# Attention logits on half and quarter rows of TensorE instead of full rows with copied queries

## What was changed

The logits of a pair become six products of 64 rows, three for each head: k_hi q_hi, k_lo q_hi, k_hi q_lo. Head 0 lies on partitions 0 to 63 and head 1 on 64 to 127, as the projection leaves them, and the two alternate. The mask rows are a product of 4 rows for each head, on partitions 0 to 3 and 32 to 35; the maximum is a product of one row for each head, on partitions 64 and 96. In a step TensorE issues the six products of pair k + 1, the two maxima of pair k and the two mask products of pair k + 1. The maxima of pair k + 1 are therefore found from `lga_done`, which the mask products now set. The copies of query rows are gone, ScalarE and VectorE split both heads in one instruction of 128 partitions, VectorE's split of pair k + 2 goes ahead of the block maxima of pair k + 1, and the keys are loaded as they are stored, in 128 partitions.

```diff
-        ka = sb("ka", [P, 2, PAIRS, T], F32R)
-        kb = sb("kb", [P, 2, PAIRS, T], F32R)
+        k_hi_s = sb("k_hi_s", [P, PAIRS, T], F32R)
+        k_lo_s = sb("k_lo_s", [P, PAIRS, T], F32R)
         vv = sb("vv", [P, H, 2, D], F32R)
         x_f = sb("x_f", [P, XT, Q], F32)
         x_hi = sb("x_hi", [P, 2, XT, Q], F32R)
         x_lo = sb("x_lo", [P, 2, XT, Q], F32R)
-        qa = sb("qa", [P, 2, 2, Q], F32R)
-        qb = sb("qb", [P, 2, 2, Q], F32R)
+        q_hi_s = sb("q_hi_s", [P, 2, Q], F32R)
+        q_lo_s = sb("q_lo_s", [P, 2, Q], F32R)
+        rows = sb("rows", [P, 2, Q], F32R)
+        row_w = sb("row_w", [P, LAYERS, T], F32R)
         probs = sb("probs", [P, 2, Q], F32)
         p_hi = sb("p_hi", [P, 2, Q], F32R)
         p_lo = sb("p_lo", [P, 2, Q], F32R)
...
                     sp.wait_ge(y_out[t], 16 * (c - NCH + 1))
                 sp.dma_start(x_f[:, t, :], src[t * P:(t + 1) * P, col:col + Q]).then_inc(x_in[t], 16)
-            def load_sup(c, buf):
+            def load_sup(c):
                 at = c % CPB * Q
-                need(sp, lga_done, 2 * (PAIRS * (c - 1) + 6 + buf) + 2)
-                sp.dma_start(qa[EXT:EXT + 4, buf, :, :].bitcast(F32),
-                             sup_d[:, at:at + Q].unsqueeze(1).to_broadcast([4, 2, Q])).then_inc(sup_in[buf], 16)
-            def load_k(c, half, dst):
+                need(sp, lga_done, 2 * PAIRS * (c - 1))
+                for to in (0, 32):
+                    sp.dma_start(rows[to:to + 4, c % 2, :].bitcast(F32), sup_d[:, at:at + Q]).then_inc(sup_in[c % 2], 16)
+            def load_k(c, half, low):
                 l, b = c // NCH, c // CPB % B
                 ms = slice(half * 4, half * 4 + 4)
...
                     sp.wait_ge(k1_out, 16 * K_STORES)
                 else:
                     sp.wait_ge(k_out, 16 * K_STORES)
-                need(sp, lg_done, 2 * (PAIRS * (c - 1) + 4 * half + 4))
-                low, done = (slice(0, HALF), ka_in) if dst is ka else (slice(HALF, D), kb_in)
-                for k_d, rows, at in ((kh_d, slice(0, D), 0), (kl_d, low, D)):
-                    sp.dma_start(dst[at:at + rows.stop - rows.start, :, ms, :].rearrange("d h m t -> d h (m t)").bitcast(F32),
-                                 k_d[l, :, b, ms, :].rearrange("(h d) m t -> d h (m t)", h=2)[rows, :, :])\
-                      .then_inc(done[half], 16)
-            def load_ext(c, half):
-                if c == 0:
-                    sp.dma_start(ka[EXT:P, :, :, :].rearrange("r h m t -> r (h m) t").bitcast(F32),
-                                 ext_d[0, :, :].unsqueeze(1).to_broadcast([R, H, T])).then_inc(ext_in[0], 16)
-                else:
-                    need(sp, lg_done, 2 * (PAIRS * (c - 1) + 4 * half + 4))
-                    for h in range(2):
-                        sp.dma_start(ka[EXT:P, h, 4 * half:4 * half + 4, :].bitcast(F32),
-                                     ext_d[1, :, :].unsqueeze(1).to_broadcast([R, 4, T])).then_inc(ext_in[half], 16)
+                need(sp, lga_done, 2 * (PAIRS * (c - 1) + 4 * half + 4))
+                to, k_d, done = (k_lo_s, kl_d, klo_in) if low else (k_hi_s, kh_d, khi_in)
+                sp.dma_start(to[:, ms, :].rearrange("p m t -> p (m t)").bitcast(F32),
+                             k_d[l, :, b, ms, :].rearrange("p m t -> p (m t)")).then_inc(done[half], 16)
+            def load_ext():
+                for to in (0, 32):
+                    sp.dma_start(row_w[to:to + 4, :, :].bitcast(F32), ext_d[:, 0:4, :].rearrange("l r t -> r l t"))\
+                      .then_inc(ext_in, 16)
             def load_v(c, half):
                 need(sp, pv_done, PAIRS * (c - 1) + 4 * half + 4)
...
             sp.wait_ge(ext_out, 16 * LAYERS)
             sp.wait_ge(sup_out, 16 * 4)
             sp.wait_ge(pool_c, POOL_CONSTS)
-            load_ext(0, 0)
-            for buf in range(2):
-                load_sup(0, buf)
+            load_ext()
+            load_sup(0)
             load_group(0)
-            def dup_q(k):
-                buf = k % 2
-                sp.wait_ge(qhi_done, 2 * k + 2)
-                need(sp, lga_done, 2 * (k - 2) + 2)
-                sp.dma_start(qa[D:EXT, buf, :, :].bitcast(F32), qa[0:HALF, buf, :, :].bitcast(F32)).then_inc(dupa_in[buf], 16)
-                need(sp, lg_done, 2 * (k - 2) + 2)
-                sp.dma_start(qb[D:EXT, buf, :, :].bitcast(F32), qa[HALF:D, buf, :, :].bitcast(F32)).then_inc(dupb_in[buf], 16)
             def max_row(k):
                 buf = k % 2
                 sp.wait_ge(mrow_done, k + 1)
                 need(sp, lg_done, 2 * (k - 2) + 2)
-                sp.dma_start(qb[EXT:EXT + 1, buf, :, :].rearrange("p h (b q) -> p (h b) q", q=32).bitcast(F32),
-                             mrow[:, buf, :].bitcast(F32)).then_inc(mrow_in[buf], 16)
+                for h in range(2):
+                    sp.dma_start(rows[64 + 32 * h:65 + 32 * h, buf, :].rearrange("p (b q) -> p b q", q=32).bitcast(F32),
+                                 mrow[16 * h:16 * h + 16, buf, :].bitcast(F32)).then_inc(mrow_in[buf], 16)
             def rows_of(n):
...
                   .then_inc(bc_in[k % BBUF], 16)
-            load_k(0, 0, ka)
-            dup_q(0)
-            load_k(0, 0, kb)
-            dup_q(1)
-            load_k(0, 1, ka)
+            for half in range(2):
+                for low in range(2):
+                    load_k(0, half, low)
             max_row(0)
-            load_k(0, 1, kb)
             for k in STEPS:
                 if k + 1 < GROUPS:
                     load_group(k + 1)
-                if ok(k + 2):
-                    dup_q(k + 2)
                 if ok(k + 1):
                     max_row(k + 1)
                 if 0 <= k - NORM + 1 < LAST - 4:
...
                 if k >= 0 and c < TOTAL - 1:
                     if s < XT:
                         load_x(c + 1, s)
-                    if s in (5, 6):
-                        load_sup(c + 1, s - 5)
+                    if s == 5:
+                        load_sup(c + 1)
                 u = k - UNIT - 1
                 if u >= 0 and u % PAIRS >= 4:
                     store_y(u)
...
                 mm.then_inc(q_done, 1)
-            def logits_a(k):
+            def logits(k):
                 c, i, buf = k // PAIRS, k % PAIRS, k % 2
                 if c % CPB == 0 and i % 4 == 0:
-                    pe.wait_ge(ka_in[i // 4], 32 * (c // CPB + 1))
-                if k == 0:
-                    pe.wait_ge(ext_in[0], 16)
-                if c == NCH and i % 4 == 0:
-                    pe.wait_ge(ext_in[i // 4], 32 if i else 48)
-                if i < 2:
-                    pe.wait_ge(sup_in[buf], 16 * (c + 1))
-                pe.wait_ge(dupa_in[buf], 16 * (k // 2 + 1))
+                    pe.wait_ge(khi_in[i // 4], 16 * (c // CPB + 1))
+                    pe.wait_ge(klo_in[i // 4], 16 * (c // CPB + 1))
                 need(pe, p_done, 2 * (k - 2) + 2)
                 need(pe, mrow_done, k)
                 if k > 2 and (k - 2) % 4 == 0:
                     pe.wait_ge(rec_done, (k - 2) // 4)
                 if k == 1:
                     pe.wait_ge(v_done, 2)
+                for n, (kk, qq, done) in enumerate(((k_hi_s, q_hi_s, qhi_done), (k_lo_s, q_hi_s, qhi_done),
+                                                    (k_hi_s, q_lo_s, qlo_done))):
+                    pe.wait_ge(done, k + 1)
+                    for h in range(2):
+                        at = slice(h * D, (h + 1) * D)
+                        pe.matmul(lg_ps[buf][h][:, :], kk[at, i, :], qq[at, buf, :], start=(n == 0), stop=False,
+                                  skip_group_check=True)
+            def mask_rows(k):
+                c, i, buf = k // PAIRS, k % PAIRS, k % 2
+                if k == 0:
+                    pe.wait_ge(ext_in, 32)
+                if i == 0:
+                    pe.wait_ge(sup_in[c % 2], 32 * (c // 2 + 1))
                 for h in range(2):
-                    pe.wait_ge(qhi_done, 2 * k + h + 1)
-                    pe.matmul(lg_ps[buf][h][:, :], ka[:, h, i, :], qa[:, buf, h, :], start=True, stop=False,
+                    at = slice(32 * h, 32 * h + 4)
+                    pe.matmul(lg_ps[buf][h][:, :], row_w[at, c // NCH, :], rows[at, c % 2, :], start=False, stop=False,
                               skip_group_check=True).then_inc(lga_done, 1)
-            def logits_b(k):
-                c, i, buf = k // PAIRS, k % PAIRS, k % 2
-                if c % CPB == 0 and i % 4 == 0:
-                    pe.wait_ge(kb_in[i // 4], 32 * (c // CPB + 1))
-                pe.wait_ge(dupb_in[buf], 16 * (k // 2 + 1))
-                pe.wait_ge(mrow_in[buf], 16 * (k // 2 + 1))
+            def max_rows(k):
+                buf = k % 2
+                pe.wait_ge(mrow_in[buf], 32 * (k // 2 + 1))
                 pe.wait_ge(mred_done, 2 * k + 2)
                 for h in range(2):
-                    pe.wait_ge(qlo_done, 2 * k + h + 1)
```

(70 more changed lines are left out.)

## The program it belongs to

```python
def layer(hidden_states, encoder_hidden_states, mask_A, mask_B, Wq, Wk, Wv, Wo, bo, token_indices_A, token_indices_B):
    q = hidden_states @ Wq                    # (2, 2048, 1024)
    k = encoder_hidden_states @ Wk            # (2, 128, 1024)
    v = encoder_hidden_states @ Wv
    # split into 16 heads of 64
    logits = jnp.einsum('bhqd,bhkd->bhqk', q, k) * 64 ** -0.5
    col_bias = zeros((HW, T))
    col_bias = col_bias.at[:, token_indices_A].set((-20.0 * (1.0 - mask_A))[:, None])
    col_bias = col_bias.at[:, token_indices_B].set((-20.0 * (1.0 - mask_B))[:, None])
    probs = jax.nn.softmax(logits + col_bias, axis=-1)
    out = jnp.einsum('bhqk,bhkd->bhqd', probs, v)
    return merge_heads(out) @ Wo + bo + hidden_states

x = layer(x, ctx, fk1, fk0, *weights_0)
x = layer(x, ctx, fk1, fk0, *weights_1)
```

## The kernel as it stood

| | |
|---|---|
| time, median of 3 runs | 1072.9 us (1072.16 to 1076.16) |
| time of the profiled execution | 1072.86 us |
| its span | 1071.1 us |
| TensorE matmul busy | 1049.3 us, 98%, 4960 matmuls |
| TensorE weight load busy | 867.1 us, 81%, 4960 loads |
| VectorE busy | 876.3 us, 82% |
| ScalarE busy | 742.5 us, 69% |
| GpSimd busy | 732.3 us, 68% |
| DMA | 165.36 MB in 101646 packets, mean 154 GB/s |
| granted TensorE clock | 1.0 |

### One profiled run, no edit

The page is one execution under the profiler, slowest core; times in us unless marked ns, Lnnn a source line. Parts: engine busy times, 40 slices in busy tenths (PEclk is TensorE's granted clock), DMA queues, the critical chain, the costliest instruction groups (busy, mean ns, idle before and its releaser), DMA issues.

```text
span 1071.1 us, 17626 instructions
## 1 busy us (share of the span) xinstructions
PE 1049.3 (98%) x4960; PEld 867.1 (81%) x4960; DVE 876.3 (82%) x1425; ACT 742.5 (69%) x1290; POOL 732.3 (68%) x579
## 2 busy tenths in 40 slices
PE   6999999999999999999999999999999999999998
PEld 6889977888888888888887888888787788888867
DVE  8768779988888888889997998888787788888873
ACT  5556768776776767677776877776767667777661
POOL 2012459787777868687776868687776768687673
PEclk9999999999999999999999999999999999999999
DMA  7966655363646544354747564453647554353542
GB/s 291 330 208 190 198 161 180 110 172 83 168 125 187 145 134 134 105 171 113 219 118 217 160 176 127 112 152 83 180 114 199 120 142 130 110 156 82 145 127 99
DMA packets 101646, 165.36 MB, mean 154 GB/s; under 512 B 34192, under 2 KB 40496, under 8 KB 100400
## 3 DMA queue, kind: packets, MB, share of 16 engines
q1 hardware_dynamic: 101216, 164.22, 53.0%
q10 hardware_dynamic: 336, 0.02, 0.0%
HBM read 103.83 MB, written 26.28 MB: 121 GB/s over the span
## 4 chain that ended last, share of the span: by engine, by line
PE 93%; DMA 2%; POOL 1%; SPq 1%; DVE 1%; issue 1%; ACT 1%; POOLq 0%; DVEq 0%
PE bank L626 31%; PE bank L551 31%; PE bank L610 10%; PE bank L575 5%; PE bank L588 5%; PE bank L682 2%; DMA qa<-qa 2%; PE bank L667 2%; PE bank L664 2%; PE bank L690 2%; PE bank L598 1%; POOL p_lo L1146 1%; SPq L460 0%; PE bank L618 0%; ACT qa L747 0%
## 5 line engine op out<-in xcount | busy, mean ns | idle before, releaser
L1146 POOL TENSOR_TENSOR p_lo<-probs,p_hi 128x512 fp32r<-128x512 f32 x256 | 326.0, 1294 | 122.4 <-ACT p_hi L831 122.3
L747 ACT CAST qa<-bank 64x512 fp32r<-64x512 f32 x256 | 148.9, 582 | 239.2 <-PE bank L551 234.3
L1126 POOL TENSOR_TENSOR o_f<-o_f,bc 128x512 f32<-128x512 f32 x128 | 165.7, 1295 | 173.0 <-DMA bc<-rows_d 172.8
L955 DVE TRANSPOSE_TENSOR_REDUCE mred<-bank 128x16 f32<-128x512 f32 x256 | 167.8, 693 | 85.4 <-PE bank L575 85.2
L626 PE MATMUL bank<-o_hi,wo_hi 128*128 128x512 f32 x512 | 210.2, 411 | 0.0
L626 PE MATMUL bank<-o_lo,wo_hi 128*128 128x512 f32 x512 | 200.2, 391 | 0.0
L626 PE MATMUL bank<-o_hi,wo_lo 128*128 128x512 f32 x512 | 200.1, 391 | 0.0
L947 DVE TENSOR_TENSOR qb<-bank,qa 64x512 fp32r<-64x512 f32 x256 | 171.1, 669 | 8.6 <-ACT qa L747 4.6
L1053 DVE TENSOR_TENSOR o_f<-bank,o_f 64x512 f32<-64x512 f32 x256 | 169.6, 662 | 5.4 <-ACT o_f L838 1.4
L1133 POOL TENSOR_TENSOR o_lo<-o_f,o_hi 128x512 fp32r<-128x512 f32 x124 | 164.2, 1324 | 8.6 <-ACT o_hi L849 4.7
L1039 DVE TRANSPOSE_TENSOR_REDUCE dsum<-probs 128x16 f32<-128x512 f32 x256 | 162.5, 667 | 0.4 <-ACT probs L824 0.4
(11 more groups left out here) (130 smaller groups left out, 1521.3 us busy)
## 6 DMA issues: line engine op xcount, KB each, us to landing
bc<-rows_d SPq DMA_DIRECT2D x128, 256.0 KB
qa<-qa SPq DMA_DIRECT2D x128, 128.0 KB, 2.4
qb<-qa SPq DMA_DIRECT2D x128, 128.0 KB, 2.4
x_f<-x_d SPq DMA_DIRECT2D x36, 256.0 KB, 4.3
x_f<-xT SPq DMA_DIRECT2D x32, 256.0 KB, 4.2
res<-xT SPq DMA_DIRECT2D x32, 256.0 KB, 4.4
x_d<-res SPq DMA_DIRECT2D x32, 256.0 KB, 4.5
res<-x_d SPq DMA_DIRECT2D x28, 256.0 KB, 4.3
```

What stands on the lines that cost most here:

```text
L747: nc.scalar.copy(qa[0:D, buf, h, :], q_bank(k)[h * D:(h + 1) * D, :]).then_inc(qhi_done, 1)
L955: nc.vector.tensor_reduce(mred[:, buf, 16 * h:16 * h + 16], lg_ps[buf][h][:, :].rearrange("p (b q) -> p b q", q=32), AX_X, ALU.max, apply_ ...
L1126: nc.gpsimd.tensor_tensor(o_f[:, k % OBUF, :], o_f[:, k % OBUF, :], bc[:, k % BBUF, :], ALU.mult).then_inc(on_done, 1)
L1146: nc.gpsimd.tensor_tensor(p_lo[:, h, :], probs[:, h, :], p_hi[:, h, :], ALU.subtract).then_inc(plo_done, 1)
```

## Timing with the edit

Run time went up by 7.2%.

| | before | after |
|---|---|---|
| time, median | 1072.68 us (1072.16 to 1076.16, 4 runs) | 1150.17 us (1149.28 to 1152.58, 4 runs) |
| span of the profiled execution | 1071.1 us | 1149.1 us |
| ratio after to before | | 1.0719, 95% interval 1.0690 to 1.0747 |

The account below looks back on a forecast made before the run. TensorE was taken to bound the kernel. Weight loads and changes of row division together add about 0.18 us in each of 128 pairs, +23 us, less some 3 us of waits: 1093 us, range 1068 to 1165.

Parts of the forecast that it names:

- the two terms of the loss: On TensorE, per pair: ten weight loads add 0.1 to 0.25 us, three changes of row division 0.05 to 0.1 us.
- TensorE bounds the kernel, the rest lies beside it: From 400 to 650 us TensorE is busy 248.23 of 250 us; only its own instructions count, not copies, splits or key loads.
- The waits: Waits on TensorE from work beside its path fit into its idle time, about 5 us; some 3 us would go.
- The ten logits products of a pair make four turns: Per pair on TensorE, products on separate rows overlap: three turns and one turn, 0.91 us as before, nothing won at best.
- The opposite case, no overlap: Halves of TensorE's array don't overlap at all: six turns more a pair, 174 us, about 1245 us; chance one in eight.
- The weight loads overfill the turns of the halves and of the rows: Ten loads replace four; a pair about fills a 0.227 us turn, four overfill the rows' turn: 0.1 to 0.25 us more.
- Three changes of row division cost 0.05 to 0.1 us a pair: TensorE's array goes full, halves, quarters, full in each pair; the three changes were to cost 0.05 to 0.1 us together.
- The bound that the prediction used: For weight loads on TensorE: two matmuls of 256 columns follow each other in 0.12 us, load included.
- The price: Transpose of the maxima and matmul behind it take 0.34 us against about 0.29: 0.05 us for a shape change and back.

## Afterwards

### Why the direction was right and the size was wrong

The forecast was slower, 1093 us, +20 us over the 1072.9 us known then; the time was 1150.2 us, +77.5 us. The step that sized the loss failed. The time fell inside the range of 1068 to 1165 by luck: the two terms of the loss at their upper bounds, 0.25 us for the weight loads and 0.1 us for the changes of shape, make 0.35 us for each of the 128 pairs of heads, 45 us, and so about 1115 us; nothing that the sum named leads to 1150.

The main cause: TensorE's array is split by rows (all 128, halves of 64, quarters of 32), and its rows are divided anew three times for each pair of heads (full to halves for the logits, halves to quarters for the maxima's and masks' rows, quarters to full for the values), and each change costs 0.21 us of TensorE, which is busy for 98% of the span. 3 x 0.21 x 128 = 81 us, less about 3 us of idle time that vanished elsewhere. It is shown by two runs with another number of changes, a turn being the 0.227 us between the starts of two full products of 512 columns: with the third term of the logits moved behind the products of the maxima's and masks' rows (the row products), so four changes with the same instructions, the kernel took 1176.9 us, 26.7 us or 0.21 us a pair more; with the row products padded to 64 rows, so two changes but one turn more, it took 1153.3 us where the extra turn alone would give 1179. The trace of the changed kernel shows the same without any edit: 0.63 us a pair beyond the turns.

Step by step:

- **TensorE bounds the kernel, the rest lies beside it: right.** 75 us less VectorE work, 64 us less ScalarE work and 36 MB less DMA bought nothing but a part of the idle time; from 400 to 650 us TensorE's busy time went from 248.23 to 250.00 us of 250. The waits were put at some 3 us less; TensorE's idle time fell from 21.8 to 18.6 us.
- **The ten logits products of a pair make four turns, as many as the four full products before, so nothing is won at best: right.** With all six logits products put on the same half the kernel took 1238.2 us, 88 us more, which is the three turns a pair (3 x 0.227 x 128 = 87 us) that the overlap of halves saves. The opposite case, no overlap, which the prediction gave one chance in eight, thus did not hold. The Trainium skill, in TensorEngine Tiling (Array Packing), section Key Properties, says that tiles operate independently. The traces agree: the two heads' products start together, and the four row products within 0.01 us.
- **The weight loads overfill the turns of the halves and of the rows, 0.1 to 0.25 us a pair: wrong.** Loads on separate rows start together too (for both heads at 604.37 us of the changed kernel's trace, for the four row products at 605.27 and 605.28). With the masks' two products and loads left out the kernel took 1148.1 us, 2.1 us less, 0.02 us a pair and within the noise. The bound that the prediction used, 0.12 us from one product of 256 columns to the next, was a bound on loads of the full array, one after another, and says nothing of loads that run side by side.
- **Three changes of row division cost 0.05 to 0.1 us a pair: wrong, and this is the step that failed.** They cost 0.63 us. The price was taken from the transpose of the maxima, which loses about 0.05 us with the product behind it; but that one keeps the full 128 rows and only uses 32 of the 128 columns. In the trace of the kernel before, its weights and those of the product behind it are still loaded one product ahead (at 605.36 for a start at 605.59, and at 605.59 for one at 605.62). The transpose streams only 128 columns, by an estimate 0.227 / 4 = 0.06 us, and loads follow one another after 0.11 us (605.59 to 605.70); the difference fits the 0.05 us lost, as time for a load that a short product cannot hide and not for a change of shape. No run tests that. At a change of rows the next load starts only when the old products are through. The loads were priced too high and the changes far too low: +0.18 us a pair in all against 0.63 us measured. The 0.18 us also lies low between the prediction's own bounds for the two terms, 0.15 and 0.35 us together; their middle would have given 32 us. The same section of the Trainium skill says that changing the tiling mode, and not just the tile, drains the engine; the trace agrees, and gives the price here: about 0.1 us with no start and about 0.1 us of an exposed load.

What could have sized the term before the run: in the trace of the kernel before, a load of 0.19 us normally hides behind the product ahead of it, and a product lasts 0.39 us by the records although the next follows after 0.227. If a change waits until the array is empty, both can show. An estimate from these rows is (0.39 - 0.227) + 0.19 = 0.35 us a change, 136 us for the 384 changes of the kernel. A term from nothing to that would have been fair; 81 us were measured.

### What to carry to other kernels

Products on separate rows of the array are worth their turns (three turns of 0.227 us saved by halves here), but a stretch between two changes of the row division has to save clearly more than 0.21 us for each change: put products of the same division together and change seldom. Padding small products with zero rows up to the division of their neighbours costs about as much as the change that it saves when it adds one turn (1153.3 us against 1150.2). Where it adds no turn it should win, which no run here shows. The busy share of TensorE does not show the loss, since a product's modelled duration covers the gap; read it from the starts in the timeline, and from weight loads that start together with their own matmuls.

### What the runs showed that was not expected

Products on different halves of the rows do not have to be issued alternately. With head 0's three products ahead of head 1's the kernel took 1151.8 us (one run), within 2 us of the changed kernel, where strict order of starts would have cost two more turns, 58 us; the records show the fourth product in the program starting with the first. The Trainium skill, in TensorE: Matmul & The Clock Gate, section The mechanism, says that the starts of matmuls keep the program's order without reordering. Here the measurement differs, and it decides: the six products on one half followed one another at 0.23 us in the run with all of them there, but between the halves the program's order did not hold.
